# An audio tower with a recurrent scan and sparse experts: token stage and projections of a group in one walk

## What was changed

A group's token stage and its projections stand in one walk, the one ahead of its scan, so that there is one walk less. The gate projection and the current-token term move from that walk into the walk of the group's own scan. Inside a walk the slot tables are new (v comes first of the projections, then k, decay and r), the expert layer's norm is in slots 16 to 28 of the third scan's walk, and expert steps start in slot 6 of the fourth scan's walk. `SOONER`, with which the second group's token stage ran 8 slots early, is gone.

```diff
-AHEAD_SLOT = {"tok0": 17, "tok1": 18, "mean": 21, "var": 25}
-AHEAD_STEP = {"diff": 10, "gate": 20, "cent": 23, "xn": 28, "sx": 28, "xxx": 30}
-SOONER = {1: 8}
-FRONT_SLOT = {"m": 0, "m4": 1, "td": 6, "ww0": 8, "ww1": 8, "k0": 10, "k1": 11, "v0": 13, "v1": 14, "r0": 15, "r1": 16,
-              "g0": 22, "g1": 23,
-              **{f"delta{f}{c}": (3, 5, 7, 9, 12)[f] for f in range(NMIX) for c in range(NC)}}
-RUK_SLOT = {"ruk0": 24, "ruk1": 26}
+AHEAD_SLOT = {"tok0": 0, "tok1": 1, "mean": 4, "var": 7}
+AHEAD_STEP = {"gate": 3, "cent": 5, "xn": 9, "sx": 10, "xxx": 11}
+DIFF_STEP = 26
+FRONT_SLOT = {"m": 12, "m4": 13, "td": 20, "ww0": 23, "ww1": 23, "v0": 18, "v1": 19, "k0": 21, "k1": 22, "r0": 24, "r1": 25,
+              **{f"delta{f}{c}": (17, 16, 15, 19, 21)[f] for f in range(NMIX) for c in range(NC)}}
+ADD_TURN = {2: 1, 1: 2, 3: 3, 4: 4}
+GATE_SLOT = {"g0": 1, "g1": 2}
+RUK_SLOT = {"ruk0": 3, "ruk1": 5}
+EXP_SLOTS, TANH_SLOTS = (7, 22), (12, 31)
...
-NORM_WALK, FIRST_STEP_WALK, STEP_LAG = NG, NG + 1, -2
-NORM_SLOT = {"mean": 2, "var": 7, "turn0": 14, "turn1": 15, "turn2": 16}
+NORM_WALK, FIRST_STEP_WALK, STEP_LAG = NG - 1, NG, 6
+NORM_SLOT = {"mean": 16, "var": 20, "turn0": 26, "turn1": 27, "turn2": 28}
...
-    return [(at(s + 1), at(s), at(s - 1), at(s - 2)) for s in range(-1, NG + 3)]
+    return [(at(s + 1), at(s + 1), at(s), at(s - 1)) for s in range(-1, NG + 2)]
...
-        stages = {"front": [(front, FRONT_SLOT), (ahead, ahead_slot)],
-                  "tail": [(tail, TAIL_SLOT), (front, RUK_SLOT), (scan, SCAN_SLOT)]}[kind]
+        stages = {"front": [(front, FRONT_SLOT), (ahead, AHEAD_SLOT), (scan, GATE_SLOT)],
+                  "tail": [(tail, TAIL_SLOT), (scan, RUK_SLOT), (scan, SCAN_SLOT)]}[kind]
...
-                if n == NORM_WALK and u == 8:
+                if n == NORM_WALK and u == FRONT_SLOT["m4"] + 2:
...
-                    for e, use in enumerate(("r1", "g1")):
-                        if u == FRONT_SLOT[use] + 3:
-                            filled(sp, use, NG - 1)
-                            load_w1(sp, e)
-                if n == NORM_WALK and u == FRONT_SLOT["g1"] + 4:
+                    if u == FRONT_SLOT["r1"] + 3:
+                        filled(sp, "r1", NG - 1)
+                        load_w1(sp, 0)
+                if n == FIRST_STEP_WALK and u == GATE_SLOT["g1"] + 1:
+                    filled(sp, "g1", NG - 1)
+                    load_w1(sp, 1)
+                if n == FIRST_STEP_WALK and u == GATE_SLOT["g1"] + 2:
...
-                    wait(pe, xf_ready, g * (NMIX - 1) + f)
+                    wait(pe, xf_ready, g * (NMIX - 1) + ADD_TURN[f])
...
-                    if u == ahead_at("diff", g) and g > 0:
-                        wait(pool, x_loaded, 16 * (g + 1))
-                        wait(pool, h_ready, g)
-                        make_diff(nc.gpsimd, g)
+                    if u == DIFF_STEP and g + 1 < NG:
+                        wait(pool, x_loaded, 16 * (g + 2))
+                        wait(pool, h_ready, g + 1)
+                        make_diff(nc.gpsimd, g + 1)
```

More of the change, by code:

```diff
@@ L109, in steps_of @@
     return [q for q in range(at * STEPS // STEP_SLOTS, (at + 1) * STEPS // STEP_SLOTS) if 0 <= q < NQ]
-def ahead_at(step, g):
-    return (AHEAD_SLOT | AHEAD_STEP)[step] - SOONER.get(g, 0)
 def pe_uses(kind):
@@ L120, in pe_uses @@
     for n, (ahead, front, scan, tail) in enumerate(walks()):
-        ahead_slot = {use: ahead_at(use, ahead) for use in AHEAD_SLOT}
-        stages = {"front": [(front, FRONT_SLOT), (ahead, ahead_slot)],
-                  "tail": [(tail, TAIL_SLOT), (front, RUK_SLOT), (scan, SCAN_SLOT)]}[kind]
+        stages = {"front": [(front, FRONT_SLOT), (ahead, AHEAD_SLOT), (scan, GATE_SLOT)],
+                  "tail": [(tail, TAIL_SLOT), (scan, RUK_SLOT), (scan, SCAN_SLOT)]}[kind]
         uses += ((n, slot, order, use, g) for order, (g, slots) in enumerate(stages) if g is not None
@@ L707, in slot @@
                     choose_rows()
-                if n == 1 and u == FRONT_SLOT["m4"] + 1:
+                if n == 0 and u == FRONT_SLOT["m4"] + 1:
                     turn_places()
@@ L878, in slot @@
             def slot(n, u, ahead, front, scan, tail):
-                if u == 0 and front == 0:
-                    set_up()
                 if n == 0 and u == 0:
@@ L886, in slot @@
                     compare_lists(EARLY, E)
-                if n == 1 and u == 0:
+                if n == 0 and u == FRONT_SLOT["m"]:
+                    set_up()
                     place_rows()
-                if n == 1 and u == 3:
+                if n == 0 and u == FRONT_SLOT["m4"] + 1:
                     take_places()
@@ L896, in slot @@
                     nc.vector.tensor_tensor(moe_cent, h_moe[:], mean, ALU.subtract).then_inc(read_sem("mean", MOE), 1)
-                if n == NORM_WALK and u == 12:
+                if n == NORM_WALK and u == NORM_SLOT["var"] + 4:
                     dve.wait_ge(moe_rstd_ready, 1)
@@ L901, in slot @@
                     last.then_inc(moe_xn_ready, 1)
-                if n == NORM_WALK and u == FRONT_SLOT["delta40"] + 12:
+                if n == NORM_WALK and u == UNITS - 2:
                     dve.wait_ge(biases_ready, 16 * 4)
@@ L906, in slot @@
                         make_pick(e)
-                if n == FIRST_STEP_WALK and u == 0:
+                if n == FIRST_STEP_WALK and u == RUK_SLOT["ruk1"] + 1:
                     filled(dve, "ruk1", NG - 1)
@@ L918, in slot @@
                 if scan is not None:
+                    for c in range(NC):
+                        if u == RUK_SLOT[f"ruk{c}"] + 1:
+                            use = f"ruk{c}"
+                            filled(dve, use, scan)
+                            was_read(dve, f"v{c}", scan)
+                            nc.vector.tensor_tensor(y_now[:, scan % 2, c, 0:cols(scan)],
+                                                    bank_of(use, scan)[:, 0:cols(scan)],
+                                                    v_f[:, scan % 2, c, 0:cols(scan)], ALU.mult) \
+                                .then_inc(read_sem(use, scan), 1)
                     if u == TAKE_0:
@@ L980, in slot @@
                                 .then_inc(read_sem(use, g), 1)
[L981 to L986, removed]
                 if ahead is not None:
                     g = ahead
-                    if u == ahead_at("gate", g):
+                    if u == AHEAD_STEP["gate"]:
                         was_read(dve, "tok0", g)
@@ L998, in slot @@
                                                        th[:, :, 0:cols(g)], ALU.mult, ALU.add).then_inc(h_ready, 1)
-                    if u == ahead_at("cent", g):
+                    if u == AHEAD_STEP["cent"]:
                         filled(dve, "mean", g)
@@ L1003, in slot @@
                             .then_inc(read_sem("mean", g), 1)
-                    if u == ahead_at("xn", g):
+                    if u == AHEAD_STEP["xn"]:
                         wait(dve, rstd_ready, g + 1)
@@ L1010, in slot @@
                         last.then_inc(xn_ready, 1)
-                    if u == ahead_at("sx", g) and g == 0:
+                    if u == AHEAD_STEP["sx"] and g == 0:
                         dve.wait_ge(xn_ready, 1)
                         make_sx(nc.vector, g)
-                    if u == ahead_at("xxx", g):
+                    if u == AHEAD_STEP["xxx"]:
                         if g == 0:
@@ L1070, in slot @@
                     g = ahead
-                    if u == ahead_at("diff", g) and g > 0:
-                        wait(pool, x_loaded, 16 * (g + 1))
-                        wait(pool, h_ready, g)
-                        make_diff(nc.gpsimd, g)
-                    if u == ahead_at("sx", g) and g > 0:
+                    if u == DIFF_STEP and g + 1 < NG:
+                        wait(pool, x_loaded, 16 * (g + 2))
+                        wait(pool, h_ready, g + 1)
+                        make_diff(nc.gpsimd, g + 1)
+                    if u == AHEAD_STEP["sx"] and g > 0:
                         wait(pool, xn_ready, g + 1)
@@ L1183, in slot @@
                     nc.scalar.activation(moe_sq, moe_cent, ACT.Square).then_inc(moe_squared, 1)
-                if n == NORM_WALK and u == 10:
+                if n == NORM_WALK and u == NORM_SLOT["var"] + 3:
                     inverse_root(rstd[:, 0:MT], "var", MOE, eps1, moe_rstd_ready)
@@ L1194, in slot @@
                 if n < FIRST_STEP_WALK:
-                    exp_at = FRONT_SLOT["g1"] + 2 - SOONER.get(ahead, 0)
-                    tanh_at = exp_at + 2 if ahead in SOONER else UNITS - 1
-                    if (front is not None and u == FRONT_SLOT["td"] + 2) or u == exp_at:
+                    if u in EXP_SLOTS:
                         exp_tables()
-                    if (front is not None and u == FRONT_SLOT["ww0"] + 3) or u == tanh_at:
+                    if u in TANH_SLOTS:
                         tanh_tables()
@@ L1203, in slot @@
```

(13 more changed lines are left out.)

## The computation

```python
h = tok(x, w)                       # 250 -> 125 tokens: softmax over pairs
h = h + attn(layernorm(h), ...)     # RWKV-6
h = h + ffn(layernorm(h), ...)      # 8 experts over the first 2048 tokens
# attn, for x = layernorm(h):
sx = shift(x) - x
xxx = x + sx * time_maa_x
m = tanh(xxx @ tm_w1).reshape(Bb, Tt, 5, A)
delta = einsum('btfa,fac->btfc', m, tm_w2)
xw, xk, xv, xr, xg = [x + sx * (time_maa_wkvrg[i] + delta[:, :, i]) for i in range(5)]
r, k, v, g = xr @ Wr, xk @ Wk, xv @ Wv, silu(xg @ Wg)
w = exp(-exp(time_decay + tanh(xw @ td_w1) @ td_w2))
# per head, over time: a = k v^T
y = r (state + u a);  state = w * state + a
return (groupnorm(y) * g) @ Wo
```

## The kernel as it stood

| what | us |
|---|---|
| median of 3 runs | 525.28 (522.95 to 536.17) |
| profiled execution | 525.08 |
| its span, slowest core (cores 517.8 to 523.2) | 523.2 |
| busy: TensorE, VectorE, GpSimd, ScalarE | 350.2, 374.8, 207.5, 144.9 |
| first product of the four scans starts at | 84.21, 168.45, 256.27, 360.83 |
| last scan of the fourth group ends at | 456.0 |
| two copies of k in the first projections start at | 61.12, 62.91 |
| token stage on VectorE, all 4 groups (lines 993, 997, 1002, 1008, 1020) | 4.7 + 6.6 + 4.8 + 7.1 + 8.8 = 32.0 |
| TensorE busy from 40 to 80 us | 38.3 |

### Its profile

One profiled execution on the slowest core, in us unless ns is written; L12 is line 12 of the kernel. 1 busy time (PEld: TensorE's weight loads), 2 busy tenths in 40 slices (PEclk: granted clock), 3 DMA queues, 4 the chain that ended last, 5 costly groups with the idle time before them and its releaser, 6 DMA issues. The chain is left out here.

```text
span 523.2 us, 4382 instructions; the slowest of 8 cores (517.8 to 523.2 us)
## 1 busy us (share of the span) xinstructions
PE 350.2 (67%) x1222; PEld 172.9 (33%) x1222; DVE 374.8 (72%) x494; ACT 144.9 (28%) x246; POOL 207.5 (40%) x183
## 2 busy tenths in 40 slices
PE   0669997498365489675648946734295475299496
PEld 0233443133121133221213312322253253177475
DVE  2787437999999999999999999329967584901110
ACT  0041662133034034214204412222052014024222
POOL 0021323497436469544646754204535242500000
PEclk9778998699686879997578988675878779579799
DMA  7220053234362333433357375863897969788541
GB/s 200 76 79 0 1 169 86 81 116 136 88 187 78 99 88 110 134 95 101 79 160 195 93 205 166 64 113 99 137 223 49 293 44 305 76 103 102 171 161 61
DMA packets 39852, 63.11 MB, mean 121 GB/s; under 512 B 4000, under 2 KB 37776, under 8 KB 39824
## 3 DMA queue, kind: packets, MB, share of 16 engines
q1 hardware_dynamic: 26464, 42.08, 40.1%
q10 hardware_dynamic: 13360, 20.70, 12.2%
HBM read 56.23 MB, written 4.10 MB: 115 GB/s over the span
## 5 line engine op out<-in xcount | busy, mean ns | idle before, releaser
L1060 POOL TENSOR_TENSOR rs<-r_s,state 128x500 f32<-128x500 f32 x128 | 157.5, 1238 | 159.3 <-DVE state L860 157.6
L860 DVE TENSOR_TENSOR_SCAN state<-w_ps,kv 128x500 f32<-128x500 f32 x120 | 143.8, 1199 | 4.1
L845 DVE TENSOR_TENSOR kv<-vrep,k_ps 128x500 f32<-128x500 f32 x120 | 80.4, 670 | 36.0 <-DMA vrep<-v_rows 30.5
L603 PE MATMUL front<-ahead_buf,x_f 128*104 128x256 f32 x128 | 42.0, 415 | 24.7 <-ACT x_f L1159 20.8
L1085 POOL TENSOR_TENSOR x_f<-x_f,xn 128x500 f32<-128x500 f32 x32 | 36.3, 1158 | 41.8 <-DVE x_f L961 41.8
L592 PEld LDWEIGHTS front<-m_buf,x_f 128*128 128x128 f32 x256 | 41.7, 211 | 33.6 <-DMA ahead_buf<-in_W 15.0
L592 PE MATMUL front<-m_buf,x_f 128*128 128x104 f32 x256 | 42.7, 294 | 14.3 <-DMA ahead_buf<-in_W 13.6
L697 PE MATMUL y_ps<-rs,value_sum 128*32 128x500 f32 x256 | 38.6, 678 | 16.7 <-DVE y L870 12.1
L1159 ACT ACTIVATE x_f<-front,b 128x104 f32<-128x104 f32 x64 | 21.2, 345 | 84.9 <-PE front L592 84.7
L527 PE MATMUL front<-m_buf,tm_w 128*128 128x500 f32 x80 | 41.3, 642 | 3.1 <-DVE ahead_buf L896 1.7
L519 PE MATMUL tail<-y,w_o 128*128 128x500 f32 x32 | 21.7, 818 | 21.8 <-DVE h_res L946 21.8
(11 more groups left out here) (141 smaller groups left out, 480.9 us busy)
## 6 DMA issues: line engine op xcount, KB each, us to landing
vrep<-v_rows SPq DMA_DIRECT2D x128, 250.0 KB, 3.4
x_f<-in_W ACTq DMA_DIRECT2D x6, 1024.0 KB, 11.7
ahead_buf<-in_W ACTq DMA_DIRECT2D x6, 1024.0 KB, 11.4
ahead_buf<-in_x ACTq DMA_DIRECT2D x3, 1000.0 KB, 6.7
ahead_buf<-in_W SPq DMA_DIRECT2D x2, 1024.0 KB, 9.8
x_f<-in_W SPq DMA_DIRECT2D x2, 1024.0 KB, 6.3
v_rows<-v_f ACTq DMA_DIRECT2D x8, 250.0 KB, 3.6
out<-h_res ACTq DMA_DIRECT2D x3, 500.0 KB, 11.4
```

The source lines that it names most:

```text
L603: nc.tensor.matmul(o_bank[0:PLACES, 0:C], hid[:, q % HID_RING, :], w2[:, e % 2, n, :], start=(n == 0), stop=(n == NF - 1)).then_inc(hid_us ...
L845: nc.vector.tensor_tensor(kv[:, 0:cols(g)], vrep[:, u % VREP_RING, 0:cols(g)], keys, ALU.mult) \
L860: nc.vector.tensor_tensor_scan(state[:, u % RING, 1:cols(g) + 1], w, kv[:, 0:cols(g)], 0.0, ALU.mult, ALU.add).then_inc(scanned, 1)
L1060: nc.gpsimd.tensor_tensor(rs[:, (g * UNITS + u) % RS_RING, 0:cols(g)], r, state[:, u % RING, 0:cols(g)], ALU.mult) \
```

## A guess before measuring

VectorE was taken to bound the walks with a scan, token stage and projections the front, experts' weights the end. Minus 13.5, plus 10, minus 13, plus 17 made about even: 524 us, 8 chances in 10 between 507 and 540.

## Timing with the edit

The kernel now needs 1.9% more time.

| | us |
|---|---|
| before, median | 524.75 |
| after, median of 5 runs | 535.25 (531.23 to 538.7) |
| ratio after / before | 1.0189, 95% interval 1.0138 to 1.024 |
| profiled execution after, and its span | 532.24, 530.4 (core 4) |

The kernel became 1.9% slower. In some executions the cores of one die are granted a lower clock and the kernel takes longer: medians are over all runs, ratios over the others only, and of the experiment that joins two edits just two of four runs are left, so it has no ratio.

The account below looks back on a forecast made before the run.

Parts of the forecast that it names:

- first scan earlier, without the second group's token stage, gates and current-token terms: Before the first scan: 9.5 us after the last r product and 4 us of TensorE uses go, minus 13.5 us.
- tighter chains, as seen in the first two walks: Inside a walk: tighter chains may add 2 us.
- token stage added to the third walk: Third scan's walk: the token stage's VectorE work, 8.0 us a group, now also lies there, plus 8 us.
- the 17.9 us wait moves from the third walk to the fourth and stays: Third scan's walk: its 17.9 us wait moves with the first weights and stays, so no gain or loss.
- fourth walk loses one of its three other waits: Fourth scan: expert steps start eight slots later, so one wait for value rows of 12.5 to 15.8 us goes, minus 13.
- one more expert behind the last scan: Behind the last scan: one expert more, 15 to 18 us each, paced by a 13.9 us weight load, plus 17 us.
- The way to the slower side that the prediction named: Expert behind the scan costs 17 us while transfers still stall the fourth scan three times: 538 us; slower by over 2%, 0.28.

Follow-up runs that it names:

- the experiment that joins two edits: Changed kernel with second-layer weights five slots later, last group's gate projection and current-token term in the third walk, and early expert steps: median 518.88 us.

## Looking back

### Why the prediction was wrong

It said about even, 524 us; the kernel took 535.25 us, 1.9% more than before. In what follows a walk is the 32 slots around one group's scan, value rows are the 250 KB that DMA brings for each unit of a scan, and an expert's lists are the places and weights of its tokens, which DMA copies from one partition of SBUF to all 128.

The main cause: the change starts the expert steps eight slots later against the fourth scan, so one more expert runs behind the last scan, and that stretch grew from 67.2 to 84.2 us, while the fourth scan's walk got back only 7.8 us of waits. With this start alone put late, the kernel before took 536.89 us, 12.2 us more than its 524.72; with the early start put back in the changed kernel (and the last group's gate projection put early in both kernels compared), 528.75 us instead of 537.6. The second cause is a new stall of 11.8 us in the third walk; with it taken away the changed kernel took 527.15 us. With both undone two runs took 512.39 and 515.85 us (the median of all four is 518.88), beside 521.34 to 525.74 us before.

The measured column compares the two profiled executions (spans of 523.2 and 530.4 us); its terms are rounded.

| step of the prediction | forecast, us | measured, us |
|---|---|---|
| first scan earlier, without the second group's token stage, gates and current-token terms | -13.5 | -15.5 |
| tighter chains, as seen in the first two walks | up to +2 | -3.0 |
| token stage added to the third walk (VectorE's busy time there) | +8 | +3.6 |
| the 17.9 us wait moves from the third walk to the fourth and stays | 0 | -1.6 |
| new wait in the third walk | no term | +11.8 |
| fourth walk loses one of its three other waits | -13 | -7.8 |
| rest of the third and fourth walk, most of it VectorE's work that moved | no term | +2.8 |
| one more expert behind the last scan | +17 | +17.0 |
| sum | about 0 | +7.2 |

- **The front was right, its exact size partly luck.** The first scan started at 68.7 us instead of 84.2. On the eight cores of these two executions it started at 63.5 to 68.7 us after and at 80.8 to 84.2 before. In other kernels with the same first walks it started on the profiled core anywhere from 65.8 us (granted clock 0.95 up to there) to 71.8 us (0.83).
- **The expert behind the scan was right in size.** What paces it was only half seen: the prediction read weight loads of 13.9 us. With the experts' lists read from HBM, not 128 times from one partition of SBUF, that stretch fell from 84.2 to 63.9 us with the same weights, at a granted clock of 1.00 instead of 0.86.
- **The first step that failed is the price of the fourth walk's waits.** The prediction took the length of a transfer in the chain of waits (12.5 to 15.8 us) for the price of a wait, and took 13 us off. VectorE's idle times at those three places were 4.8, 8.8 and 7.8 us, 21.4 together. With the expert steps eight slots later in the kernel before, one place went, as forecast, and 15.0 us were left: one expert less is worth 6.4 us in waits there, not 13. In the changed kernel it was 7.8.
- **The second is a wait that it put at nothing.** It said that the 17.9 us wait at the end of the third walk moves with the first weights and stays. A wait of 16.3 us did turn up at the start of the fourth walk, but it goes with the experts' first lists: with the lists read from HBM the longest wait for value rows in that walk was 1.24 us. Beside it stood 11.8 us in the third walk that the sum does not have. SyncE issues value rows up to four units ahead, the load of the second-layer weights now stood two slots behind the product (m4) that frees their buffer, where it stood seven before, and SyncE issued nothing for 10 us. With the same load five slots later the third walk took 92.95 us instead of 101.9. The Trainium skill, DMA: Bandwidth & Descriptors, section "Issuing engines are not separate DMA queues", says that another issuing engine saves only issue time, because the 16 engines are shared. Nothing here speaks against the sharing, and no run here tried another issuing engine; what was lost was neither bandwidth nor time to issue but SyncE's wait, since the same bytes from the same queue cost almost nothing once it didn't wait.
- **The third walk** gained 8.4 us of token-stage work, but VectorE's busy time rose by only 3.6 us: 2.2 us of zeroing moved into the fourth walk, and other groups, such as the products with a key tile in SBUF (3.4 to 2.4 us), ran shorter. In the kernel with both causes undone, where the zeroing stands in the third walk again, the busy time there was 91.1 us, 7.8 above before. VectorE's idle time in the third walk fell by 6.2 us after the change, since a wait of 11.8 us stands where one of 17.9 stood.
- **The way to the slower side that the prediction named**, 538 us by the expert behind the scan at its price with the fourth scan stalled three times, came near in time but partly by luck. The expert cost what it said, and the fourth scan did stall at three places, but the longest of them was the lists' wait that came over from the third walk. It left out the 11.8 us in the third walk, which larger gains than forecast in the front and in VectorE's work nearly made up.

What stays open: how the growth of waits in the third and fourth walk divides between the lists and the weights slot by slot, since the lists' share was measured only by taking all of them away; and what the kernel before would gain from lists in HBM, which was not run.

### What to carry to other kernels

Price a wait by the idle time of the engine that bounds the stage, not by the length of the transfer in the chain of waits: behind a ring of buffers the two differ by the work that the ring holds (here 12.5 us beside 4.8, with four units of about 1.9 us in the ring). When stages are moved between slots, look at every queue that issues in order and ahead of the work: a condition that was long met in the old slot may use up the lead in the new one. And when a load-bound stage trails the main loop, count how many of its steps a new schedule leaves behind the loop before counting what the front saves.

### What the runs showed of the hardware that was not expected

One partition of SBUF read 128 times, 149 KB in all, took 13.4 to 16.7 us to land at the start of the fourth walk, four such transfers at a time, and for that time the 16 DMA engines were 70 to 90% busy at about 25 GB/s; the same size from 128 rows in HBM landed in 4.5 us at the median, and the whole kernel fell from 535.25 to 489.04 us (the lists there do not hold the tokens' own places and weights). The Trainium skill, SBUF — State Buffer, section "Door 1: The DMA port swizzle", ties DMA bandwidth to the number of SBUF ports that the partitions reach, 27.2 GB/s for each; one partition reaches one port, and the 24 to 32 GB/s of these slices agree. What the runs add is that this read also held up the weights that ScalarE issues on the other queue: they landed in 10.5 and 13.0 us at the median with the lists from SBUF, and in 6.2 and 8.0 us without.
